# Attention stacks copied from SBUF to SBUF by DMA, in three buffers, with the batch loop unrolled

## The chip, the cores and the metric

The kernel runs on one core of a Trainium2 chip. The metric is the device time of one execution in microseconds (us), the median over several runs; lower is better.

## What is computed

Two transformer layers on x of 8 batches x 256 tokens x 128 features, float32. The change touches the attention of the first layer alone:

```python
Q = einsum('bsd,hdk->hbsk', h, W_query)      # 16 heads of 8
K = einsum('bsd,hdk->hbsk', h, W_key)
V = einsum('bsd,hdv->hbsv', h, W_val)
attn  = softmax(einsum('hbqk,hbnk->hbqn', Q, K) / sqrt(8), axis=-1)
heads = einsum('hbqn,hbnv->hbqv', attn, V)
x = x + ga * einsum('bqhv,hve->bqe', heads, W_out)
```

Behind it come a mixture of experts, a linear attention and a soft mixture of slots (`experts`, `linear_attention`, `slots`); these stay as they are.

## The kernel before

`prepare` loads and splits weights, clears tiles and norms the first batch. `attention` then runs ten *windows* of 16 steps each; window b works on batch b (`front`), on the end of batch b-1 (`back`), on the output of batch b-2 (`tail`), and prepares batches b+1 and b+2 (`nxt`, `nxt2`). The order of the work in a window is written out by hand per engine, by the step number k; semaphores are counted up and each wait names the count. On PE, ACT and DVE the windows 2 to 5 are two turns of a loop (`windows`, line 384), the others are straight code; SP has them all as straight code.

A product of float32 accuracy is made of float32r parts, high and low. Each head has only 8 rows of Q and of K, so the kernel *stacks* them: 24 rows per head (high x high, high x low, low x high), four heads to a group, 96 rows for one matmul. `qs` (128 partitions x 4 groups x 256) holds the stacked Q, `kblk` (128 x 4 groups x 4 heads x 256) the stacked K in blocks, with zeros in the other heads' rows. Rows 96 to 127 hold the negated row maxima and the ones that add them.

How a batch's stacks come about, with lines of the kernel before:

- PE makes Q and K in `project` (lines 720 to 728, six matmuls into the PSUM tile `qk`), in window b-1 at step 3. ACT copies the high part, `high` (630, step 4); DVE subtracts the low part, `low` (490, step 5).
- SP writes both to a DRAM scratch tensor `stacks`: six DMAs of 128 KB (`write_stacks`, 432). Then it waits for all six, and for the last matmul of batch b-2 that reads the buffer (`need(sp, s["st_ps"], ...)`, 437), and reads back: four DMAs of 96 KB into `kblk` (440) and one of 384 KB into `qs` (441). There are two `qs` and two `kblk`.
- PE's first step of window b waits for these five (734).

A step of PE is `scores` (739: one matmul of 512 columns into one of two PSUM tiles `ring`) and `shifted` (762: two matmuls of 256 columns into one of two tiles `st`, with the maxima added; these run 11 steps behind and so reach into the next window). DVE takes the maximum of each `ring` tile (587), which frees it; ACT takes the exponential of each `st` tile (642), which frees that. Every fourth step PE multiplies with V (`products`, 774). `maxima` (752 on PE, 634 on ACT) brings the negated maxima into `qs`.

In the prologue SP does the same for batch 0 and then issues the loads of later weights; DVE writes the constant rows of the second `kblk` (612); POOL makes low parts (405).

Of the kernel before, what the change touches and what calls it, by code (L numbers as in the profile page):

```python
# [13 lines left out]
P = 128  # L14
# [4 lines left out]
HB = 4  # L19
HG = H // HB  # L20
STACK = 3 * DK
M_ROW = HB * STACK
# [20 lines left out]
def row_constants():  # L43

    rows = np.zeros((P, HG, HB), np.float32)
    for g, i in itertools.product(range(HG), range(HB)):
        r = M_ROW + (g % 2) * 2 * HB + 2 * i
        rows[r:r + 2, g, i] = 1.0
    return np.ascontiguousarray(rows)
# [30 lines left out]
def network(nc, A, out):  # L80
    with ExitStack() as ctx:
# [20 lines left out]
        T["rows"] = sb("rows", [P, HG, HB])  # L102
# [30 lines left out]
        stacks = nc.dram_tensor("stacks", (2 * H * 3, DK, S), F32, kind="Internal").ap()  # L133
# [4 lines left out]
        with ExitStack() as held:  # L138
# [3 lines left out]
            T["qs"] = [hold(f"qs{i}", [P, HG, S], F32R) for i in range(2)]  # L142
            T["kblk"] = [hold(f"kblk{i}", [P, HG, HB, S], F32R) for i in range(2)]
# [3 lines left out]
            attention(nc, T, A, loads, gate_rows, stacks, sems)  # L147
# [11 lines left out]
def prepare(nc, T, A, loads, sems):  # L159

    with ExitStack() as own:
# [29 lines left out]
        with nc.Block() as block:  # L192
# [42 lines left out]
            def _(act):  # L235
# [7 lines left out]
                for a in range(2):  # L243
                    for j, w in enumerate((wq, wk)):
                        nc.scalar.activation(by_group(T["wqk_hi"][:, j, :].rearrange("p (h k) -> p h k", k=DK), a), by_row(w[:, :, :], a),
                                             ACT.Copy).then_inc(s["whi"], 1)
# [4 lines left out]
            def _(dve):  # L251
# [3 lines left out]
                for i in range(2):  # L255
                    nc.vector.memset(T["qs"][i][M_ROW:P, :, :].bitcast(F32), 0.0).then_inc(s["blocks"], 1)
                dve.wait_ge(s["rows"], 16)
                nc.vector.tensor_copy(T["kblk"][0][M_ROW:P, :, :, :], T["rows"][M_ROW:P, :, :].unsqueeze(3).to_broadcast([P - M_ROW, HG, HB, S])
# [4 lines left out]
                for a in range(2):  # L263
                    for j, w in enumerate((wq, wk)):
                        hi, lo = (by_group(T[name][:, j, :].rearrange("p (h k) -> p h k", k=DK), a) for name in ("wqk_hi", "wqk_lo"))
                        nc.vector.tensor_tensor(lo, by_row(w[:, :, :], a), hi.bitcast(F32), ALU.subtract).then_inc(s["wlo"], 1)
# [47 lines left out]
def attention(nc, T, A, loads, gate_rows, stacks, sems):  # L314
# [3 lines left out]
    with ExitStack() as own:  # L318
        def tmp(name, shape, dt=F32):
# [37 lines left out]
                 ["ht_ps", "ht", "ht_hi", "ht_lo", "v_ps", "v", "qk_ps", "qk_hi", "qk_lo", "stack_out", "stack", "max",  # L357
                  "s_ps", "nm_hi", "nm", "mt_ps", "mt", "st_ps", "pt", "pv", "us", "ut_ps", "rec", "o",
                  "ot_ps", "ots", "xo", "x1", "blocks"], own)
# [10 lines left out]
        STACK_OUT, STACK_IN = 6 * 16, (HB + 1) * 16  # L370
# [13 lines left out]
        def windows(eng, window):  # L384

            for b in (0, 1):
                window(b, b % 2)
            with eng.Fori(0, (B - 4) // 2) as turn:
                window(2 * turn + 2, 0, True)
                window(2 * turn + 3, 1, True)  # L390
            for b in range(B - 2, B + 2):
                window(b, b % 2)
# [7 lines left out]
        with nc.Block() as block:  # L400
            @block.gpsimd
            def _(pool):
# [6 lines left out]
                low(1, 1)  # L409
                pool.wait_ge(loads["wo"], 16)  # L410
# [13 lines left out]
            def _(sp):  # L424
                def write_stacks(b):

                    need(sp, s["stack"], STACK_IN * b)
                    rows = stacks[:, :, :].rearrange("(k h c) d s -> k c h d s", k=2, c=3)
                    for kind, c, name in ((0, 0, "qk_hi"), (1, 0, "qk_hi"), (0, 2, "qk_hi"), (1, 1, "qk_hi"), (0, 1, "qk_lo"), (1, 2, "qk_lo")):
                        src = qk_lo if name == "qk_lo" else qk_hi  # L430
                        sp.wait_ge(s[name], b + 1)
                        sp.dma_start(rows[kind, c], src[:, kind, :].bitcast(F32)).then_inc(s["stack_out"], 16)

                def read_stacks(b, par):

                    sp.wait_ge(s["stack_out"], STACK_OUT * (b + 1))
                    need(sp, s["st_ps"], 16 * (b - 1))
                    rows = stacks[:, :, :].rearrange("(k g i c) d s -> k i (c d) g s", k=2, g=HG, i=HB)
                    for i in range(HB):
                        sp.dma_start(kblk[par][i * STACK:(i + 1) * STACK, :, i, :].bitcast(F32), rows[1, i]).then_inc(s["stack"], 16)  # L440
                    sp.dma_start(qs[par][0:M_ROW, :, :].bitcast(F32),
                                 stacks[0:3 * H, :, :].rearrange("(g n) d s -> (n d) g s", g=HG)).then_inc(s["stack"], 16)

# [4 lines left out]
                def window(b, par, inner=False):  # L448
# [33 lines left out]
            def _(dve):  # L482
# [3 lines left out]
                def low(b):  # L486

                    dve.wait_ge(s["qk_hi"], b + 1)
                    need(dve, s["stack_out"], STACK_OUT * b)
# [82 lines left out]
                def window(b, par, inner=False):  # L572
# [3 lines left out]
                    for k, (g, qt, ip) in enumerate(STEPS):  # L576
# [28 lines left out]
                        if isinstance(b, int) and b >= B:  # L605
# [6 lines left out]
                nc.vector.tensor_copy(kblk[1][M_ROW:P, :, :, :], T["rows"][M_ROW:P, :, :].unsqueeze(3).to_broadcast([P - M_ROW, HG, HB, S])  # L612
                                      ).then_inc(s["blocks"], 1)
# [1222 lines left out]
```

## Time and profile before

| | us |
|---|---|
| median of 3 runs (range) | 633.62 (630.82 to 635.31) |
| the profiled execution | 636.39 |
| its span, first to last instruction | 634.6 |
| PE busy in the span | 519.4 (82%) |
| DVE busy | 400.2 (63%) |
| ACT busy | 298.4 (47%) |
| mean granted PE clock, share of full speed | 0.933 |

The span is what the profile covers; 1.8 us of the execution's time lie outside it. Busy shares are means over stages with different limits, so a stage is read by itself.

### The profile page before, as it was taken

The numbers are of one execution on the slowest core, as the hardware profiler recorded it, in microseconds if no ns is written. First come the engines' busy times: TensorE is split into PE (matmuls) and PEld (weight loads), VectorE is DVE, ScalarE is ACT, GpSimd is POOL, SyncE is SP. The second block draws the span as 40 slices with busy tenths as digits, with TensorE's granted clock in tenths as the row PEclk, the third lists the DMA queues.
The fourth block names the chain that finished last, engine by engine and source line by source line (L and its number), as shares of the span: only waits on it lengthen the run. The fifth ranks groups of instructions, "written<-read, shape, count | busy, mean of one in ns | idle before, by whom it ended". The sixth has DMA issues, their size and how long they took to land. (4 is left out here: it accounts for less than half of the span.)

```text
span 634.6 us, 9376 instructions
## 1 busy us (share of the span) xinstructions
PE 519.4 (82%) x3098; PEld 409.7 (65%) x3098; DVE 400.2 (63%) x1065; ACT 298.4 (47%) x513; POOL 150.5 (24%) x171
## 2 busy tenths in 40 slices
PE   2348889899986579889999999768736899999985
PEld 2235667666654458678777788456625788888874
DVE  7437877788777466786976867346633565555541
ACT  1106666667675335547446554322302344555452
POOL 4411110100000026454554556502111111111000
PEclk9999998999999589999999999668956899999999
DMA  9363333233221000000000000000000000000002
GB/s 205 91 179 85 97 100 99 64 88 95 56 78 56 18 0 2 0 0 2 0 2 2 0 1 2 0 1 0 2 0 1 0 2 1 0 0 2 2 7 60
DMA packets 34077, 22.16 MB, mean 35 GB/s; under 512 B 12699, under 2 KB 32757, under 8 KB 34037
## 3 DMA queue, kind: packets, MB, share of 16 engines
q1 hardware_dynamic: 27266, 21.45, 12.4%
q10 hardware_dynamic: 6770, 0.21, 0.6%
q8 instruction: 21, 0.34, 0.2%
q14 instruction: 20, 0.16, 0.1%
HBM read 14.29 MB, written 7.36 MB: 34 GB/s over the span
## 5 line engine op out<-in xcount | busy, mean ns | idle before, releaser
L587 DVE TENSOR_REDUCE a_mx<-a_ring 128x2 f32<-128x512 f32 x128 | 86.2, 686 | 36.2 <-PE a_ring L739 36.1
L954 POOL TENSOR_TENSOR e_aw_lo<-e_aw,e_aw_hi 128x512 fp32r<-128x512 f32 x68 | 88.4, 1307 | 67.7 <-ACT e_aw_hi L1105 67.6
L642 ACT ACTIVATE a_pt<-a_st 128x512 f32<-128x512 f32 x128 | 74.8, 596 | 39.4 <-PE a_st L762 38.4
L739 PE MATMUL a_ring<-a_kblk,a_qs 96*128 96x512 f32 x128 | 64.5, 510 | 21.4 <-DMA a_qs<-stacks 18.5
L1032 DVE TENSOR_TENSOR e_su<-e_sg,e_u 128x512 f32<-128x512 f32 x68 | 46.5, 684 | 37.8 <-PE e_u L1163 23.0
L1100 ACT ACTIVATE e_sg<-e_g 128x512 f32<-128x512 f32 x68 | 40.4, 594 | 52.4 <-PE e_g L1163 52.2
L762 PE MATMUL a_st<-a_qs,a_kblk 128*128 128x256 f32 x256 | 55.8, 300 | 1.2 <-ACT a_qs L634 1.2
L1105 ACT ACTIVATE e_aw_hi<-e_aw 128x512 fp32r<-128x512 f32 x68 | 42.4, 627 | 26.0 <-DVE e_aw L1041 24.4
L762 PEld LDWEIGHTS a_st<-a_qs,a_kblk 128*128 128x128 f32 x256 | 47.7, 196 | 10.3 <-ACT a_qs L634 3.4
L739 PEld LDWEIGHTS a_ring<-a_kblk,a_qs 96*128 96x128 f32 x128 | 25.9, 204 | 40.2 <-DVE a_mx L587 16.9
L1041 DVE TENSOR_TENSOR e_aw<-e_su,e_w 128x512 f32<-128x512 f32 x64 | 43.9, 688 | 8.2 <-POOL e_aw_lo L954 1.5
L64 POOL TENSOR_TENSOR veps<-mv,eps 128x2 f32<-128x2 f32 (+1 forms) x24 | 5.7, 236 | 135.6 <-DVE mv L58 135.5
L774 PE MATMUL a_u<-a_pt,a_vaug 128*32 128x256 f32 x512 | 34.3, 385 | 0.0
L1731 PE MATMUL s_mb<-w,s_hid 128*128 128x128 f32 x256 | 30.0, 275 | 0.7 <-ACT s_hid L1697 0.7
L1181 PE MATMUL e_y<-e_aw_hi,down_hi 128*128 128x512 f32 x68 | 27.4, 403 | 3.2 <-POOL e_aw_lo L954 3.2
L1731 PEld LDWEIGHTS s_mb<-w,s_hid 128*128 128x128 f32 x256 | 29.2, 192 | 1.1 <-ACT s_hid L1697 1.1
L1161 PE MATMUL e_u<-e_h_hi,gu_hi 128*128 128x512 f32 x68 | 28.1, 414 | 1.8 <-DVE e_su L1032 1.6
L1161 PE MATMUL e_g<-e_h_hi,gu_hi 128*128 128x512 f32 x68 | 28.7, 423 | 0.0
L1163 PE MATMUL e_g<-e_h_hi,gu_lo 128*128 128x512 f32 x68 | 27.6, 405 | 0.0
L1162 PE MATMUL e_u<-e_h_lo,gu_hi 128*128 128x512 f32 x68 | 27.5, 404 | 0.0
L1163 PE MATMUL e_u<-e_h_hi,gu_lo 128*128 128x512 f32 x68 | 27.5, 404 | 0.0
L1162 PE MATMUL e_g<-e_h_lo,gu_hi 128*128 128x512 f32 x68 | 27.3, 402 | 0.0
(318 smaller groups left out, 1173.7 us busy)
## 6 DMA issues: line engine op xcount, KB each, us to landing
stacks<-a_qk_hi SPq DMA_DIRECT2D x32, 128.0 KB, 2.4
a_kblk<-stacks SPq DMA_DIRECT2D x32, 96.0 KB
a_qs<-stacks SPq DMA_DIRECT2D x8, 384.0 KB
stacks<-a_qk_lo SPq DMA_DIRECT2D x16, 128.0 KB, 2.4
out_dram<-x SPq DMA_DIRECT2D x1, 896.0 KB, 4.6
p_wmod<-in_L_wmod_dram SPq DMA_DIRECT2D x2, 384.0 KB
wln_b<-n_L_ffn_expert_gate_dram SPq DMA_DIRECT2D x1, 512.0 KB, 11.0
raw<-n_L_ffn_expert_gate_dram SPq DMA_DIRECT2D x1, 512.0 KB, 9.0
```

The source lines that it names most:

```text
L587: nc.vector.tensor_reduce(mx[:, qt, g, 2 * ip:2 * ip + 2], ring[k % 2][:, :, :], AX.X, ALU.max).then_inc(s["max"], 1)
L642: nc.scalar.activation(pt[:, g % 2, nt, 2 * ip:2 * ip + 2, :], st[k % 2][:, :, :], ACT.Exp, scale=ATTN_SCALE).then_inc(s["pt"], 1)
L739: nc.tensor.matmul(ring[k % 2][:, :, :].rearrange("p a n -> p (a n)"), qs[par][0:M_ROW, g, qt * P:(qt + 1) * P], kblk[par][0:M_ROW, g, 2 * ...
L762: last = nc.tensor.matmul(st[k % 2][:, a, :], kblk[par][:, g, 2 * ip + a, nt * P:(nt + 1) * P], qs[par][:, g, :], start=True, stop=True)
L954: nc.gpsimd.tensor_tensor(aw_lo[:, n % HL, :], aw[:, n % AW, :], aw_hi[:, n % HL, :].bitcast(F32), ALU.subtract).then_inc(s["aw_lo"], 1)
L1032: nc.vector.tensor_tensor(su[:, n % SU, :], sg[:, n % 2, :], u_ps[n % 2][:, :], ALU.mult).then_inc(s["su"], 1)
L1041: nc.vector.tensor_tensor(aw[:, n % AW, :], su[:, n % SU, :], w_ps[p % 2][:, :], ALU.mult).then_inc(s["aw"], 1)
L1105: nc.scalar.activation(aw_hi[:, n % HL, :], aw[:, n % AW, :], ACT.Copy).then_inc(s["aw_hi"], 1)
L1161: nc.tensor.matmul(d, T["gu_hi"][:, j, p, :], x_hi, start=True, stop=False)
L1162: nc.tensor.matmul(d, T["gu_hi"][:, j, p, :], x_lo, start=False, stop=False)
L1163: nc.tensor.matmul(d, T["gu_lo"][:, j, p, :], x_hi, start=False, stop=True).then_inc(s[done], 1)
L1731: last = nc.tensor.matmul(mb[:, k * P:(k + 1) * P], hid[:, j, k * P:(k + 1) * P], T["w2"][:, j, :], start=(j == 0), stop=(j == HC - 1))
```

## The change

1. `stacks`, `write_stacks` and `read_stacks` go. Each batch's stacks are made by 15 DMAs straight from `qk_hi` and `qk_lo` into `qs` and `kblk` (`stack_copy`, `COPIES`): three of 128 KB into `qs`, twelve of 32 KB into 8 partitions of `kblk`. For that the weights' columns are put in another order (`by_digit`, `by_head`), the 96 rows are ordered part by part instead of head by head, and `kblk` is laid out head before group.
2. Three `qs` and three `kblk` instead of two. SP waits for batch b-2's matmuls before it fills batch b+1's buffer, where it waited for batch b-1's. The third `kblk` is cleared by POOL and gets its constant rows from DVE in the prologue of `attention`; the third `qs` gets one more DVE memset in `prepare`.
3. In the prologue SP issues nine of batch 0's copies and ACT six.
4. The loop over windows 2 to 5 is unrolled on PE, ACT and DVE.
5. `project` moves from step 3 to 2, `high` from 4 to 3, `low` from 5 to 4; second `heads` from 2 to 3, second `output` from 3 to 5, `outputs_transposed` from 6 to 7 and its copy on ACT from 7 to 8.

```diff
-STACK = 3 * DK
-M_ROW = HB * STACK
+STACK = HB * DK
+M_ROW = 3 * STACK
+DEEP = 3
...
-            T["qs"] = [hold(f"qs{i}", [P, HG, S], F32R) for i in range(2)]
-            T["kblk"] = [hold(f"kblk{i}", [P, HG, HB, S], F32R) for i in range(2)]
+            T["qs"] = [hold(f"qs{i}", [P, HG, S], F32R) for i in range(DEEP)]
+            T["kblk"] = [hold(f"kblk{i}", [P, HB, HG, S], F32R) for i in range(DEEP)]
...
+        def by_digit(w, a):
+            return w.rearrange("p (i d f a) -> p a i d f", i=HB, d=DK, a=2)[:, a]
+        def by_head(w, a):
+            return w.rearrange("p (f i a) d -> p a i d f", i=HB, a=2)[:, a]
...
+        COPIES = [("qk_hi", 0, i) for i in (None, *range(HB))] + [("qk_hi", 1, i) for i in (None, *range(HB))] + [("qk_lo", 2, i) for i in (None, *range(HB))]
+        def stack_copy(eng, b, name, n, i):
+            src = qk_lo if name == "qk_lo" else qk_hi
+            eng.wait_ge(s[name], b + 1)
+            if i is None:
+                c = (0, 2, 1)[n]
+                eng.dma_start(qs[b % DEEP][c * STACK:(c + 1) * STACK, :, :].bitcast(F32), src[:, 0, :].bitcast(F32)).then_inc(s["stack"], 16)
+            else:
+                r = n * STACK + i * DK
+                eng.dma_start(kblk[b % DEEP][r:r + DK, i, :, :].bitcast(F32),
+                              src[i * STACK:(i + 1) * STACK, 1, :].bitcast(F32)).then_inc(s["stack"], 16)
...
                 low(1, 1)
+                nc.gpsimd.memset(kblk[2][0:M_ROW, :, :, :].bitcast(F32), 0.0).then_inc(s["zero"], 1)
                 pool.wait_ge(loads["wo"], 16)
...
                     if nxt:
-                        write_stacks(b + 1)
-                        read_stacks(b + 1, 1 - par)
-                write_stacks(0)
-                read_stacks(0, 0)
+                        need(sp, s["st_ps"], 16 * (b - 1))
+                        if b + 1 == 2:
+                            sp.wait_ge(s["zero"], 1)
+                        for name, n, i in COPIES:
+                            stack_copy(sp, b + 1, name, n, i)
+                for name, n, i in COPIES:
+                    if i not in (2, 3):
+                        stack_copy(sp, 0, name, n, i)
...
-                        if tail and k == 3:
+                        if nxt and k == 4:
+                            low(b + 1)
+                        if tail and k == 5:
                             output(b - 2, 1)
-                        if nxt and k == 5:
-                            low(b + 1)
...
-                nc.vector.tensor_copy(kblk[1][M_ROW:P, :, :, :], T["rows"][M_ROW:P, :, :].unsqueeze(3).to_broadcast([P - M_ROW, HG, HB, S])
-                                      ).then_inc(s["blocks"], 1)
+                for k in range(1, DEEP):
+                    nc.vector.tensor_copy(kblk[k][M_ROW:P, :, :, :], T["rows"][M_ROW:P, :, :].unsqueeze(3).to_broadcast([P - M_ROW, HB, HG, S])
+                                          ).then_inc(s["blocks"], 1)
...
                 high(0)
+                for name, n, i in COPIES:
+                    if i in (2, 3):
+                        stack_copy(act, 0, name, n, i)
                 modulated(1, 1)
```

SP's queue, from the first scratch write of batch 2 to the last read (before): SP fills the buffers of one batch with this piece; a name like `a_qs<-stacks` is destination and source of the DMA.

```order
L432 DMA stacks<-a_qk_hi 16x8x256 [waits p_vinit,p_blocks]
L432 DMA stacks<-a_qk_hi 16x8x256 [waits p_vinit] x3
L432 DMA stacks<-a_qk_lo 16x8x256 [waits p_zero] x2
L440 DMA a_kblk<-stacks 24x4x256 [waits p_f_rstd,p_rows]
L440 DMA a_kblk<-stacks 24x4x256 x3
L441 DMA a_qs<-stacks 96x4x256
```

The same piece of SP's queue now, for batch 3:

```order
L404 DMA a_qs<-a_qk_hi 32x4x256 [waits p_vinit,p_f_veps]
L407 DMA a_kblk<-a_qk_hi 8x4x256 [waits p_vinit] x4
L404 DMA a_qs<-a_qk_hi 32x4x256 [waits p_vinit]
L407 DMA a_kblk<-a_qk_hi 8x4x256 [waits p_vinit] x4
L404 DMA a_qs<-a_qk_lo 32x4x256 [waits p_zero]
L407 DMA a_kblk<-a_qk_lo 8x4x256 [waits p_zero] x4
```

Eleven DMAs in two rounds, the second behind a wait for the first and for PE's `shifted` (the two semaphores in the row of the first L440), have become fifteen in one round; they wait only for ACT's and DVE's results and, in the first row, for a matmul count that lies one batch further back.

PE's queue in window 2 before, from step 2 to step 4 (register instructions of the loop stand between the matmuls; `a_qk` is `project`, `a_mb<-ident,a_us` the second `heads`):

```order
L762 MATMUL a_st<-a_qs,a_kblk 128x256 x2
L785 ISA
L787 MATMUL a_mb<-ident,a_us 128x128 x2
L738 REGISTER_ALU
L739 MATMUL a_ring<-a_kblk,a_qs 128x512
L306 REGISTER_ALU
L762 MATMUL a_st<-a_qs,a_kblk 128x256 x2
L725 MATMUL a_qk<-a_ht_hi,wqk_hi 128x256
```

The same place now, with all six matmuls of `project`:

```order
L768 MATMUL a_st<-a_qs,a_kblk 128x256 x2
L731 MATMUL a_qk<-a_ht_hi,wqk_hi 128x256
L732 MATMUL a_qk<-a_ht_lo,wqk_hi 128x256
L733 MATMUL a_qk<-a_ht_hi,wqk_lo 128x256
L731 MATMUL a_qk<-a_ht_hi,wqk_hi 128x256
L732 MATMUL a_qk<-a_ht_lo,wqk_hi 128x256
L733 MATMUL a_qk<-a_ht_hi,wqk_lo 128x256
L745 MATMUL a_ring<-a_kblk,a_qs 128x512
L768 MATMUL a_st<-a_qs,a_kblk 128x256 x2
L793 MATMUL a_mb<-ident,a_us 128x128 x2
```

`project` now stands ahead of step 3's pair of `scores` and `shifted`, and `heads` behind it; the register instructions of the loop are gone.

## Rows read from the trace of the kernel before

**Rows 1.** Busy time by stretch: windows 0, 3, 5 and 7.
```profile
core 0: us, PE busy (x) PEld busy (x) DVE busy (x) ACT busy (x) POOL busy (x), PEclk, DMA share, GB/s
39.79:56.30 16.51, 13.80 (x40) 9.38 (x40) 13.39 (x28) 6.07 (x10) 3.98 (x4) 1.00 0.59 175
...
93.32:112.99 19.67, 17.81 (x138) 13.36 (x139) 14.81 (x33) 12.76 (x24) 1.62 (x3) 0.91 0.30 82
...
130.95:148.32 17.37, 16.52 (x138) 11.95 (x138) 14.32 (x32) 12.32 (x24) 1.35 (x3) 1.00 0.33 91
...
166.13:181.88 15.75, 15.51 (x130) 10.95 (x131) 12.07 (x24) 10.82 (x20) 0.00 (x0) 1.00 0.04 10
```

**Rows 2.** Waits of PE in windows 0 to 7: total us, times, longest.
```profile
PE a_ring L739 <- DMA a_qs<-stacks: 18.5, 8, 9.8
...
PE a_st L762 <- ACT a_qs L634: 1.2, 6, 0.3
```

**Rows 3.** Timeline of SP in window 5: start, us, operation.
```profile
136.66 2.47 SPq L432 DMA_DIRECT2D stacks<-a_qk_hi  x4
...
142.92 1.55 SPq L440 DMA_DIRECT2D a_kblk<-stacks  x4
144.52 0.36 SPq L441 DMA_DIRECT2D a_qs<-stacks  x1
```

**Rows 4.** The tile stacks: DMA issue ns, min/median/max, and time to landing.
```profile
L432 SPq DMA_DIRECT2D stacks<-a_qk_hi x32: 523/600/617, 28.0 to 155.8; - x32
L440 SPq DMA_DIRECT2D a_kblk<-stacks x32: 296/375/1065, 33.8 to 161.8; - x32
...
L441 SPq DMA_DIRECT2D a_qs<-stacks x8: 359/359/461, 35.5 to 162.2; - x8
...
DMA to landing us min/median/max: 2.3/2.4/3.5
```

**Rows 5.** Timeline of PE and ACT in window 5, around `project`.
```profile
134.66 0.50 PE L762 MATMUL a_st<-a_qs,a_kblk 128*128 128x256 f32 x2 [0.16 <-ACT a_qs L634]
135.00 0.28 PE L725 MATMUL a_qk<-a_ht_hi,wqk_hi 128*128 128x256 f32 x1
...
134.64 1.24 ACT L642 ACTIVATE a_pt<-a_st 128x512 f32<-128x512 f32 x2
135.99 0.60 ACT L630 ACTIVATE a_qk_hi<-a_qk 128x512 fp32r<-128x512 f32 x1
```

**Rows 6.** Timeline at the end of window 3.
```profile
111.21 1.07 ACT L642 ACTIVATE a_pt<-a_st 128x512 f32<-128x512 f32 x2
...
111.57 0.56 DVE L512 TENSOR_SCALAR a_nm<-a_mx 128x16 fp32r<-128x16 f32 x1
...
112.99 0.49 PE L739 MATMUL a_ring<-a_kblk,a_qs 96*128 96x512 f32 x1 [1.73 <-DMA a_qs<-stacks]
```

**Rows 7.** Timeline of the prologue of attention and of SP's queue behind it.
```profile
27.39 0.60 ACT L630 ACTIVATE a_qk_hi<-a_qk 128x512 fp32r<-128x512 f32 x1 [2.54 <-PE a_qk L727]
28.01 2.54 SPq L432 DMA_DIRECT2D stacks<-a_qk_hi  x4
...
29.25 2.29 DVE L612 CAST a_kblk<-rows 32x4096 fp32r<-32x4096 f32 x1
...
31.09 1.03 POOL L405 TENSOR_TENSOR a_ht_lo<-a_ht,a_ht_hi 128x256 fp32r<-128x256 f32 x1 [4.50 <-ACT a_ht_hi L625]
...
35.45 0.36 SPq L441 DMA_DIRECT2D a_qs<-stacks  x1
...
39.79 1.22 PE L739 MATMUL a_ring<-a_kblk,a_qs 96*128 96x512 f32 x2 [9.83 <-DMA a_qs<-stacks]
...
42.64 0.44 SPq L474 DMA_DIRECT2D a_slot<-n_L_ffn_slot_embeds_dram  x1
```

**Rows 8.** Timeline of prepare: a DVE cast beside POOL memsets.
```profile
1.56 6.52 DVE L254 CAST ones_r<-ones 128x128 fp32r<-128x128 f32 x1 [1.56 <-POOL ident L217]
...
4.33 3.51 POOL L226 MEMSET a_kblk<- 96x4096 f32 x1
```

More of the change, by code:

```diff
@@ L43, in row_constants @@
 def row_constants():
-    rows = np.zeros((P, HG, HB), np.float32)
+    rows = np.zeros((P, HB, HG), np.float32)
     for g, i in itertools.product(range(HG), range(HB)):
         r = M_ROW + (g % 2) * 2 * HB + 2 * i
-        rows[r:r + 2, g, i] = 1.0
+        rows[r:r + 2, i, g] = 1.0
     return np.ascontiguousarray(rows)
@@ L101, in network @@
         T["eps"] = sb("eps", [P, 8])
-        T["rows"] = sb("rows", [P, HG, HB])
+        T["rows"] = sb("rows", [P, HB, HG])
         T["wo"] = sb("wo", [P, D])
@@ L254, in _ @@
                 nc.vector.tensor_copy(T["ones_r"][:, :], T["ones"][:, :]).then_inc(s["const"], 1)
-                for i in range(2):
+                for i in range(DEEP):
                     nc.vector.memset(T["qs"][i][M_ROW:P, :, :].bitcast(F32), 0.0).then_inc(s["blocks"], 1)
                 dve.wait_ge(s["rows"], 16)
-                nc.vector.tensor_copy(T["kblk"][0][M_ROW:P, :, :, :], T["rows"][M_ROW:P, :, :].unsqueeze(3).to_broadcast([P - M_ROW, HG, HB, S])
+                nc.vector.tensor_copy(T["kblk"][0][M_ROW:P, :, :, :], T["rows"][M_ROW:P, :, :].unsqueeze(3).to_broadcast([P - M_ROW, HB, HG, S])
                                       ).then_inc(s["blocks"], 1)
@@ L356, in attention @@
         s = sems("a", [c + "_" + n for c in "nf" for n in NORM_SEMS] +
-                 ["ht_ps", "ht", "ht_hi", "ht_lo", "v_ps", "v", "qk_ps", "qk_hi", "qk_lo", "stack_out", "stack", "max",
+                 ["ht_ps", "ht", "ht_hi", "ht_lo", "v_ps", "v", "qk_ps", "qk_hi", "qk_lo", "stack", "max",
                   "s_ps", "nm_hi", "nm", "mt_ps", "mt", "st_ps", "pt", "pv", "us", "ut_ps", "rec", "o",
-                  "ot_ps", "ots", "xo", "x1", "blocks"], own)
+                  "ot_ps", "ots", "xo", "x1", "blocks", "zero"], own)
         later = sems("w", ["tr", "hi", "lo", "sh_ps", "sh", "sh_lo", "sq", "ss", "sn", "snm", "sr", "slot_n", "slot_ps", "se_t",
@@ L382, in weight_rows, with windows @@
             return [(w[:, k, 4 * r:4 * r + 4, :] if k < 2 else w[:, 4 * r:4 * r + 4, :]).rearrange("p a b -> p (a b)") for w in both]
-        def windows(eng, window):
-            for b in (0, 1):
+        def windows(window):
+            for b in range(B + 2):
                 window(b, b % 2)
[L388 to L392, printed above, removed]
+        COPIES = [("qk_hi", 0, i) for i in (None, *range(HB))] + [("qk_hi", 1, i) for i in (None, *range(HB))] + [("qk_lo", 2, i) for i in (None, *range(HB))]
[9 more added lines that the diff above has]
+                              src[i * STACK:(i + 1) * STACK, 1, :].bitcast(F32)).then_inc(s["stack"], 16)
         def parts(b, inner):
@@ L424, in _ @@
             def _(sp):
[L425 to L442, printed above, removed]
                 def gates_onto(i, site, dst):
@@ L611, in _ @@
                 norm_vector_apply(nc, dve, s, "n", tiles(1), N, 1)
-                nc.vector.tensor_copy(kblk[1][M_ROW:P, :, :, :], T["rows"][M_ROW:P, :, :].unsqueeze(3).to_broadcast([P - M_ROW, HG, HB, S])
-                                      ).then_inc(s["blocks"], 1)
-                windows(dve, window)
+                for k in range(1, DEEP):
+                    nc.vector.tensor_copy(kblk[k][M_ROW:P, :, :, :], T["rows"][M_ROW:P, :, :].unsqueeze(3).to_broadcast([P - M_ROW, HB, HG, S])
+                                          ).then_inc(s["blocks"], 1)
+                windows(window)
             @block.scalar
@@ L633, in maxima @@
                     act.wait_ge(s["mt_ps"], 2 * b + half + 1)
-                    nc.scalar.activation(qs[par][M_ROW:M_ROW + MAXES, 2 * half:2 * half + 2, :],
+                    nc.scalar.activation(qs[b % DEEP][M_ROW:M_ROW + MAXES, 2 * half:2 * half + 2, :],
                                          ma[M_ROW:M_ROW + MAXES, 0:S].unsqueeze(1).to_broadcast([MAXES, 2, S]), ACT.Copy).then_inc(s["mt"], 1)
@@ L668, in window @@
                             maxima(b - 1, 1, 1 - par)
-                        if nxt and k == 4:
+                        if nxt and k == 3:
                             high(b + 1)
@@ L672, in window @@
                             products(b - 1, 0)
-                        if tail and k == 7:
+                        if tail and k == 8:
                             act.wait_ge(s["ot_ps"], b - 1)
@@ L697, in _ @@
                     act.dma_start(dst[:, :], src).then_inc(loads["weights"], 16)
-                windows(act, window)
+                windows(window)
             @block.tensor
@@ L761, in shifted @@
                     for a in range(2):
-                        last = nc.tensor.matmul(st[k % 2][:, a, :], kblk[par][:, g, 2 * ip + a, nt * P:(nt + 1) * P], qs[par][:, g, :],
+                        last = nc.tensor.matmul(st[k % 2][:, a, :], kblk[b % DEEP][:, 2 * ip + a, g, nt * P:(nt + 1) * P], qs[b % DEEP][:, g, :],
                                                 start=True, stop=True)
@@ L845, in window @@
                             maxima(b - 1, 1, nxt)
-                        if tail and k == 2:
+                        if nxt and k == 2:
+                            project(b + 1)
+                        if tail and k == 3:
                             heads(b - 2, 1)
-                        if nxt and k == 3:
-                            project(b + 1)
                         if front and k == 5:
                             values(b, par)
-                        if tail and k == 6:
+                        if tail and k == 7:
                             outputs_transposed(b - 2)
@@ L869, in _ @@
                 transposed(1)
-                windows(pe, window)
+                windows(window)
 def experts(nc, T, A, loads, sems):
```

28 lines of the change are left out of this document (13 added, 15 removed).

## The prediction

> **What bounds the kernel now.** I began with the table of stretches, cut at the first `scores` of each window [rows 1]. Windows 0 to 6 take 126.3 us together (39.79 to 166.13), 18.05 on average; window 7, which prepares no further batch, takes 15.75. In window 5 PE is busy for 16.52 of 17.37 us and DVE for 14.32, so PE is close to its limit; what is left over is waiting. The list of PE's waits says on what [rows 2]: 18.5 us, in 8 pieces, on the last DMA out of the scratch; the longest, 9.8 us, is the prologue, and the other seven are the window boundaries, 8.7 us or 1.25 each. Then I read SP's timeline [rows 3] to see why the boundary waits: in window 5, which starts at 130.95, the high parts are sent out at 136.66, the reads start at 142.92 only, since they wait for the writes and for batch b-1's last `shifted`, and the last read, 384 KB issued at 144.52, is in use at 148.32. So the path is: `project`, `high`, writes, the wait for the buffer, reads, `scores`. Windows 1 to 6 take 109.8 us (56.30 to 166.13); without six waits of 1.25 that is 102.3, and since window 3 stands out (below), the other five come to 16.9 each.
>
> **The direct copies, in a full window.** Removed are eleven DMAs in two dependent rounds, added fifteen in one. What they cost is SP's issue time and the landing of the last one. The trace has no copy from SBUF to SBUF. Its nearest rows are the writes, which read the same `qk_hi` (0.60 us of SP per issue), and the reads, which fill the same `kblk` (0.375, at most 1.065); landing is 2.4 us after issue, at most 3.5 [rows 4]. I take 0.60 for each of the fifteen, as the same source is the nearer likeness and this is also the dearer of the two medians, and 2.4 for landing. The low end is 3 x 0.60 + 12 x 0.375; the high end, 1.065 and 3.5, I keep for the range and the rivals.
>
> When may they start? In window 5 ACT starts `high` at 135.99, behind two exponentials (134.64 to 135.88), and SP goes at 136.66, 5.71 us into the window [rows 3, 5]. With `project` a step sooner, `high` comes behind the first of these exponentials, about 0.75 us earlier, so SP goes at 4.96. The last of fifteen issues begins 14 x 0.60 = 8.4 later and lands 2.4 after that: 15.8 us into the window, 13.3 at the low end. A window without its wait lasts 16.9. So the copies hide behind steps 4 to 15 of `scores` and `shifted` with 1.1 us to spare; if that cover is gone, each further 0.1 us per issue costs 1.4 us a window. The new wait on `st_ps` costs nothing: it counts batch b-2, whose matmuls end at step 10 of the window before. `qk_hi` and `qk_lo` are single tiles; `high` and `low` of the next batch wait until the copies have read them, which PE's own wait at the window's start has already ensured.
>
> What is late next? At the end of window 3 PE was ready at 111.26 (112.99 less the 1.73 it waited) [rows 6]. `scores` could go at once, but the next `shifted` needs an exponential that runs from 111.21 to about 111.8, and `scores` ahead of it takes until 111.6: 0.2 us is not recovered. DVE is in its negation until 112.35, half a us later than the first maximum would be wanted, but that maximum is needed only two `scores` later, behind `products`. So six boundaries give 6 x (1.25 - 0.2) = **6.3 us**.
>
 No row of this trace shows a copy of eight partitions, and the sum goes without it.
>
> **The prologue.** `high` of batch 0 ends at 27.99 and PE's first `scores` waited until 39.79 [rows 7]. Now SP issues nine copies and ACT six beside it, once each. By 0.60 SP's last begins 4.8 us after 28.01, by the low end (0.60 and 0.375) 3.7 us after; with 2.4 for landing that is 35.2 or 34.1. The middle, 34.6, is 5.2 us sooner: **5.2 us**. ACT's six issues push its next work, `modulated`, from 30.0 to about 31, which `project` needs only at step 2. DVE now writes constant rows twice, 2 x 2.29 from 29.25, done at 33.8: just hidden by the landing.
>
> **The first boundary.** SP is late there: from its last read of batch 0 to its last load 7.3 us go by (35.81 to 43.08) [rows 7], now from 32.1 to 33.4 on, so batch 1's copies begin at 39.3 to 40.7, their last is issued 5.9 to 8.4 later and lands at 47.6 to 51.5. Window 0 lasted 16.51 with about 1.1 of waiting, and would now end near 34.6 + 15.4 = 50.0. I count half of the wait: **0.5 us**.
>
> **The clock.** Window 3 took 19.67 with a granted clock of 0.91 where the others shown have 1.00 [rows 1]; less its wait of 1.73 it is 17.9, 1.0 more than the five. The stretch at half clock (0.53 from 94.9 to 98.4) began right after the longest boundary wait. Without the wait I expect it to go: **1.0 us**. It may come back elsewhere, so between 0 and 1.
>
> **The reorder and the rest.** With `project` ahead of step 3, its matmuls cover PE's wait for ACT's maxima (0.16 in window 5, 1.2 us in six pieces) [rows 2, 5]. The second `heads` and DVE's `output` move behind; both are wanted only at step 7. I take half, **0.6 us**. Unrolling removes register instructions; windows in the loop and outside it had the same length of 16.9, so nothing. The extra DVE memset in `prepare` stands ahead of a DVE wait that ended on a POOL memset anyway: nothing. The column order of the weights changes small ACT and DVE instructions by a fraction of a us at most.
>
> **Sum.** 6.3 + 5.2 + 0.5 + 1.0 + 0.6 = 13.6 us. From the profiled execution's 636.4 that leaves 622.8. That execution was 2.8 us above the median of the runs shown, 633.6, so on the scale of the medians I forecast 620.0.
>
> **Rivals.**
> *POOL takes the port first (like the forecast, less 2.4).* In `prepare` a DVE cast of 128x128 took 6.52 us, until POOL's memsets had ended, where one of 32x4096 takes 2.29: the two exclude each other [rows 7, 8]. The third `kblk` now has POOL's memset of 3.5 us beside DVE's second cast. If POOL asks before the first cast ends at 31.54, as its `low` did at 31.09, low and memset may run to 35.6 and the second cast to 37.9, and the first maximum, due at 35.5, comes 2.4 later: 622.4. ACT's issues of 0.42 us or more bring POOL's request behind 31.54, which I hold likelier. The Trainium skill (the same page, section "SBUF: two separate sides") calls this an exclusive lock that goes to whichever starts first; the rows agree, and by that the request times decide.
>
> *The copies land late, and the wait stays.* If an issue from SBUF into eight partitions takes 0.75 us, the last lands at 4.96 + 10.5 + 2.4 = 17.9, and a window is as good as before (18.05): 7 x 0.15 = 1 us, with 3.4 us in the prologue (28.01 + 8 x 0.75 + 2.4 = 36.4) and 0.6 for the reorder: 5 us, 628.6. For it: nothing in the trace bounds the new form. Against it: both nearest medians are below 0.68, where the wait would just be hidden.
>
> *Slower: SP's queue becomes the limit of a window.* The same mechanism at a higher price: a window cannot be shorter than 7.36 + 14 issues. From about 0.8 us per issue it is longer than 18.05 by more than the prologue gains. At 1.065, the longest issue in rows 4, a window is 22.3 us, 7 x 4.2 = 29 us more, less 0.9 in the prologue: 662. Against it: 1.065 is one case of 32.
>
> **How the numbers follow.** Forecast 0.60, POOL first 0.16, late landing 0.17, slower 0.07. What a measurement of this kernel can tell from no change is about 1%, 6.3 us: faster means below 627.3. Forecast and POOL first lie below it, and so does a third of the late cases (between 0.68 and 0.75 us): 0.82. The rest of the late cases and the mildest slow ones are within 1%: 0.12. Slower: 0.06. The range runs from 614 (all stalls and the clock recovered in full, prologue 5.7, low issue price, and a median that lies 3 lower) to 628 (late landing nearly in full).
>
> **What would show it.** Right: in the list of PE's waits no boundary wait on a DMA of more than 0.3 us; first `scores` at 34 to 35.5; windows 1 to 6 at 16.5 to 17.2 each; SP's copies done 13 to 16 us into a window. Wrong: an issue above 0.68 us on SP, a DMA still ending PE's wait at each window start, or windows of over 17.5 that wait on DVE or ACT instead.

## The result, and the profile after

The changed kernel takes 628.68 us in the median (625.09 to 631.19, 20 runs), the kernel before in the same measurement 636.29 (630.82 to 641.89, 20 runs): a ratio of 0.9875, with an interval of 0.9856 to 0.9895. It is faster, as forecast, but by 1.25% instead of 2.1%, and 628.68 lies just beyond the range. The profiled executions differ by as much: spans of 634.6 and 626.7 us. Cut at the first `scores` of each window, the 7.9 us are these (the forecast's terms beside them):

| stretch | before | after | difference | forecast |
|---|---|---|---|---|
| to the first `scores` | 39.79 | 35.75 | -4.04 | -5.2 |
| window 0 | 16.51 | 17.77 | +1.26 | -0.5 |
| windows 1 to 6 | 109.83 | 103.36 | -6.47 | -7.9 (6.3 + 1.0 + 0.6) |
| window 7 and all behind it | 468.47 | 469.82 | +1.35 | 0 |

The table of stretches after (us, busy time and count of each engine, granted clock, DMA share, GB/s), windows 0, 2, 3 and 5, to be held against [rows 1]:

```profile
core 0: us, PE busy (x) PEld busy (x) DVE busy (x) ACT busy (x) POOL busy (x), PEclk, DMA share, GB/s
35.75:53.52 17.77, 14.50 (x41) 9.58 (x41) 14.31 (x26) 5.33 (x9) 4.54 (x5) 1.00 0.46 123
...
70.58:88.00 17.42, 16.27 (x139) 11.86 (x139) 14.91 (x34) 12.63 (x25) 1.62 (x3) 1.00 0.14 48
88.00:104.95 16.95, 16.27 (x138) 11.90 (x138) 14.40 (x32) 12.23 (x24) 1.43 (x3) 1.00 0.14 47
...
121.90:139.36 17.46, 16.26 (x139) 11.88 (x139) 15.19 (x35) 12.95 (x25) 1.80 (x4) 1.00 0.14 46
```

The granted clock is 1.00 in all of them: the dip of window 3 is gone. But the boundary waits, which were to fall to 0.2, are there still. PE's waits in windows 0 to 7, as in [rows 2]:

```profile
engine line waited for: us in total, times, longest us
PE a_ring L745 <- DMA a_kblk<-a_qk_lo: 13.1, 7, 7.3
PE a_ma L758 <- DVE a_nm L516: 1.8, 1, 1.8
```

7.3 of the 13.1 are the prologue; the other six, 5.8 us, are the starts of windows 2 to 7 (0.65 to 1.22 each), now on the last copy of the low part. The second line is new, and belongs to window 0. SP's timeline in window 3 (88.00 to 104.95), as [rows 3] has it of before, and PE at its end:

```profile
start us, us, engine line op out<-in xcount [idle before <-releaser]
92.84 0.59 SPq L404 DMA_DIRECT2D a_qs<-a_qk_hi  x1
93.48 2.81 SPq L407 DMA_DIRECT2D a_kblk<-a_qk_hi  x4
96.33 0.59 SPq L404 DMA_DIRECT2D a_qs<-a_qk_hi  x1
96.97 2.81 SPq L407 DMA_DIRECT2D a_kblk<-a_qk_hi  x4
99.83 0.59 SPq L404 DMA_DIRECT2D a_qs<-a_qk_lo  x1
100.47 2.81 SPq L407 DMA_DIRECT2D a_kblk<-a_qk_lo  x4
...
104.95 0.50 PE L745 MATMUL a_ring<-a_kblk,a_qs 96*128 96x512 f32 x1 [0.65 <-DMA a_kblk<-a_qk_lo]
```

SP starts 4.84 us into the window (forecast 4.96). It then issues without a pause for 10.4 us; the last issue begins at about 102.60 (100.47 + 3 x 0.71), and PE goes 2.35 later (forecast 2.4). 4.84 + 9.76 + 2.35 = 16.95 is the window: SP's queue now sets its length. The issues by form (minimum, median, maximum in ns), to be held against [rows 4]:

```profile
L407 SPq DMA_DIRECT2D a_kblk<-a_qk_hi x60: 663/671/1246, 27.2 to 151.1; - x60
L404 SPq DMA_DIRECT2D a_qs<-a_qk_hi x16: 593/594/761, 26.5 to 147.7; - x16
```

The copies into `qs` cost what was taken, 0.59; those into 8 partitions of `kblk` cost 0.67, and with the gap 0.71 from one to the next.

### The profile page after: what moved, and what is told of

Its sections match the earlier page's. It is cut to its first block and busy times, and to the rows that moved or that the text cites. A ratio compares the mean times of both kernels' runs of the same rounds, so it can differ in the third digit from the quotient of the medians.

```text
span 626.7 us, 9096 instructions
## 1 busy us (share of the span) xinstructions
PE 520.1 (83%) x3098; PEld 410.5 (65%) x3098; DVE 402.4 (64%) x1067; ACT 297.8 (48%) x513; POOL 155.9 (25%) x172
## 5 line engine op out<-in xcount | busy, mean ns | idle before, releaser
L745 PE MATMUL a_ring<-a_kblk,a_qs 96*128 96x512 f32 x128 | 63.6, 502 | 15.2 <-DMA a_kblk<-a_qk_lo 13.1
L1737 PEld LDWEIGHTS s_mb<-w,s_hid 128*128 128x128 f32 x256 | 29.2, 192 | 1.1 <-ACT s_hid L1703 1.1
```

The lines of the kernel that those rows point to most:

```text
L745: nc.tensor.matmul(ring[k % 2][:, :, :], qs[b % DEEP][0:M_ROW, g, qt * P:(qt + 1) * P], kblk[b % DEEP][0:M_ROW, 2 * ip:2 * ip + 2, g, :], ...
L1737: last = nc.tensor.matmul(mb[:, k * P:(k + 1) * P], hid[:, j, k * P:(k + 1) * P], T["w2"][:, j, :], start=(j == 0), stop=(j == HC - 1))
```

## The experiments

**e3: the old order of steps with the direct copies.** Steps 2, 3, 4 go back to 3, 4, 5; `heads`, `output` and `outputs_transposed` too.

```diff
-                        if nxt and k == 2:
+                        if nxt and k == 3:
                             project(b + 1)
```

> The changed kernel with the whole old order: project at step 3, high at 4, low at 5, the second heads, output and outputs_transposed back. Theory 1: SP starts 0.75 us later, so windows 1 to 6 grow by 0.75 each, to 17.6 to 18.2: 4.5 us slower than the changed kernel. My prediction's view (the reorder is worth 0.6 us in all, as PE's cover for a short wait): about the same total as the changed kernel.

631.75 us (628.94 to 634.41), ratio 0.9916 (0.9883 to 0.9950). Without the order the change still gives 0.84% of its 1.25. A window ends as in the changed kernel, by the copies; SP only starts later in it:

```profile
113.46 0.59 SPq L404 DMA_DIRECT2D a_qs<-a_qk_hi  x1
...
125.55 0.50 PE L745 MATMUL a_ring<-a_kblk,a_qs 96*128 96x512 f32 x1 [0.91 <-DMA a_kblk<-a_qk_lo]
```

**e8: the new order alone, in the kernel before** (scratch, two buffers, loop).

```diff
-                        if nxt and k == 3:
+                        if nxt and k == 2:
                             project(b + 1)
```

> The kernel before, through the DRAM scratch and two deep, with nothing but the new order of steps (project, high and low one step sooner, the second heads and output one later). Theory (the order moves the whole chain that ends at the boundary, as between the changed kernel and the run with direct copies in the old order, 0.75 us per window): windows 1 to 6 shorter by about 0.75 each where they wait for the scratch, 4 to 5 us in all, ratio 0.992 to 0.994. Rival, as predicted (the order is worth 0.6 us in all): ratio 0.999. Third: the reads also wait for the batch before to be finished with the buffer, so an earlier write gains nothing: ratio 1.000 and boundary waits as before (1.25).

629.88 us (629.33 to 634.36), ratio 0.9904 (0.9867 to 0.9941). The order alone gives 0.96%, most of what the whole change gives; the predicted 0.6 us is refuted. (The parts do not add up: 0.96 and 0.84 alone, 1.25 together, each of the two uncertain by about 0.35. In the profiles both lose the dip of window 3.) SP's timeline of e8 in the window from 89.37, and PE at its end, show how:

```profile
94.62 2.60 SPq L432 DMA_DIRECT2D stacks<-a_qk_hi  x4
97.27 1.25 SPq L432 DMA_DIRECT2D stacks<-a_qk_lo  x2
100.83 1.84 SPq L440 DMA_DIRECT2D a_kblk<-stacks  x4
102.72 0.36 SPq L441 DMA_DIRECT2D a_qs<-stacks  x1
...
106.86 0.49 PE L739 MATMUL a_ring<-a_kblk,a_qs 96*128 96x512 f32 x1 [1.19 <-DMA a_qs<-stacks]
```

From SP's first issue to the next window's start 12.24 us go by through the scratch, and 12.11 in the fence of the changed kernel by fifteen direct copies. Over windows 1 to 6 of the four profiles, with this stretch called the chain:

| | starts of SP, sum | chains, sum | six windows |
|---|---|---|---|
| before: scratch, old order | 35.8 | 74.0 | 109.83 |
| e8: scratch, new order | 29.6 | 74.0 | 103.56 |
| e3: direct, old order | 34.2 | 74.2 | 108.45 |
| after: direct, new order | 29.2 | 74.1 | 103.36 |

The chains are equally long, eleven transfers in two rounds or fifteen in one, but by coincidence: they do not wait for the same thing. Through the scratch an earlier start of SP gains nothing by itself, because the reads wait longer for PE's last `shifted` of batch b-1 than for the writes. In the window of e8 the last write, issued at about 97.90, has landed by 100.3 (2.4 later, as in [rows 4]), and the reads go at 100.83, just behind that `shifted` (100.35 + 0.40); in [rows 3] the writes have landed by 142.2, the `shifted` ends at 142.85 and the reads go at 142.92. PE in e8, then SP's waits in windows 1 to 6, of before and of e8:

```profile
100.35 0.40 PE L762 MATMUL a_st<-a_qs,a_kblk 128*128 128x256 f32 x2
```
```profile
SPq L306 <- PE a_st L762: 14.5, 6, 2.6
```
```profile
SPq L306 <- PE a_st L762: 14.9, 6, 2.8
```

So in the kernel before the order helps because PE's own steps get shorter: the reads start about 11.5 us into a window of e8 and 12.0 before (13.1 in window 3, at the lower clock; once, in window 6 of before, the writes were the later). The theory's time came true, its reason did not: the third guess had the reads' wait right, but not that PE would end it sooner. With the direct copies and a third buffer SP does not wait for that `shifted` any more, and there its start does set the end: the order gives 0.8 us a window (e3 against after). Against the scratch in the same order the direct copies gain nothing in the windows (103.56 and 103.36). What they did gain, 2.5 us, is in the prologue. Unrolling the loop saved PE nothing that shows: e8 keeps the loop, and PE is busy for 16.28 us in its window 3, 16.27 in that of after.

**e1: eleven copies.** One copy of the low part into `qs`, none into `kblk`.

```diff
-[("qk_lo", 2, i) for i in (None, *range(HB))]
+[("qk_lo", 2, None)]
```

> Left out: the four copies per batch of the low part of K into kblk (the scores lose that correction); 11 copies per batch instead of 15. Theory 1 (SP's issue time is the limit: a window is the start of the copies, 4.84 us into it, plus 14 issues of about 0.70, plus 2.4 landing = 16.95): the chain is 2.8 us shorter, 14.1, the DMA waits at the boundaries go, and windows 1 to 6 fall to what they have now without the wait, 16.1 to 16.3 (103.4 us together becomes 97 to 98), total 5 to 7 us less than the changed kernel, with another 1.4 us in the prologue. Rival (the wait hides another one, of ACT or DVE, that ends almost as late): windows stay at 16.8 or more, with the same gap put down to ACT or DVE.

623.03 us (621.68 to 624.21), ratio 0.9760 (0.9696 to 0.9824). No boundary waits on a DMA any more, and windows 2 to 6 are 16.57 to 16.65 long; window 3:

```profile
84.97:101.60 16.63, 16.33 (x140) 11.86 (x139) 14.71 (x34) 12.58 (x25) 1.62 (x3) 1.00 0.13 42
```

So four issues fewer on SP free the boundary, and what bounds a window then is about 16.6.

**e4: the copies into 32 partitions instead of 8**, the same number and bytes, other rows.

```diff
-                eng.dma_start(kblk[b % DEEP][r:r + DK, i, :, :].bitcast(F32),
+                r = n * STACK
+                eng.dma_start(kblk[b % DEEP][r:r + STACK, i, 0, :].bitcast(F32),
```

> The twelve copies into kblk are given another form of the same 32 KB: 32 source partitions of 1 KB to 32 destination partitions of 1 KB, instead of to 8 partitions of 4 KB; kblk then holds the wrong rows, so the scores are not the attention's (left out: the block form of K), the times of all engines are as before. If the dear issue (0.67 us, where 0.59 is the one into qs) comes from the destination of 8 partitions: 0.59 or less, 12 x 0.08 = 1 us less of SP per batch, boundary waits 0.9 us shorter or gone. If it is the price of any copy from SBUF to SBUF of this size: 0.67 and nothing moves.

620.63 us in one run. Its issues by form:

```profile
L408 SPq DMA_DIRECT2D a_kblk<-a_qk_hi x60: 518/590/1694, 27.3 to 145.5; - x60
L404 SPq DMA_DIRECT2D a_qs<-a_qk_hi x16: 606/607/692, 26.6 to 141.9; - x16
```

0.59 instead of 0.67: the 0.08 us come from the eight-partition form of the destination. Fifteen issues take 9.54 us (88.64 to 98.18) instead of 10.44, and the waits shrink to 0.2 to 0.5 at three boundaries of the six, none at the others. The landing is shorter too. Where PE still waits for the last copy, it goes 1.88 to 1.92 after that copy's issue begins (at about 131.80 below); in the changed kernel it is 2.33 to 2.35 each time:

```profile
129.90 2.50 SPq L408 DMA_DIRECT2D a_kblk<-a_qk_lo  x4
...
133.68 0.50 PE L746 MATMUL a_ring<-a_kblk,a_qs 96*128 96x512 f32 x1 [0.20 <-DMA a_kblk<-a_qk_lo]
```

So the eight-partition form costs some 0.45 us at the landing beside its 0.08 per issue.

**e2 and e7: the preparation earlier still**, at steps 1, 2, 3 (e2) and 0, 1, 2 (e7; with it the two other edits of e6).

```diff
-                        if nxt and k == 2:
+                        if nxt and k == 1:
                             project(b + 1)
```

> project at step 1, high at 2, low at 3; else the changed kernel. Theory 1: SP starts 0.7 to 0.8 us sooner in the window, and windows 1 to 6 shrink by 0.65 to 0.8 each, until the wait is used up (0.65 in the shortest, 1.2 in the longest): 4 to 5 us in all. Rival (landing or another engine, not SP's start, sets the boundary): windows unchanged within 0.2 us.

> As the run before, with project, high and low two steps sooner than in the changed kernel (steps 0, 1 and 2). Theory: if copies that are hidden gain nothing more, the time is the same as with steps 1, 2, 3 (ratio about 0.976, windows 1 to 6 at 16.0 to 16.4). Rival (the matmuls of project come before the maxima of the batch in work and hold up scores or DVE at the start of the window): windows 0.3 to 0.8 longer, ratio 0.979 to 0.985.

e2: 624.99 us (623.44 to 626.91), ratio 0.9786 (0.9723 to 0.9849); e7: 628.15 us (626.50 to 631.97), 0.9856 (0.9764 to 0.9947). One window of each, in the columns of the table of stretches, and the start of e7's on PE:

```profile
105.98:122.94 16.96, 16.67 (x140) 11.89 (x139) 14.53 (x34) 12.68 (x25) 1.62 (x3) 1.00 0.15 49
```
```profile
88.43:105.71 17.28, 16.72 (x140) 11.92 (x139) 14.55 (x34) 12.76 (x25) 1.63 (x3) 1.00 0.14 47
```
```profile
105.71 0.47 PE L746 MATMUL a_ring<-a_kblk,a_qs 96*128 96x512 f32 x1
106.46 0.50 PE L769 MATMUL a_st<-a_qs,a_kblk 128*128 128x256 f32 x2 [0.28 <-ACT a_pt L646]
...
110.66 0.51 PE L769 MATMUL a_st<-a_qs,a_kblk 128*128 128x256 f32 x2 [0.27 <-ACT a_qs L638]
```

The DMA waits fall to 0.42 at most at the starts of windows 2 to 7 (e2) or are gone (e7), but six windows together are not shorter: 103.1 us in e2, with one at a granted clock of 0.90, and 103.4 in e7, as after. PE's own work has grown instead: it is busy for 16.5 to 16.9 us in windows 2 to 6 of e2 and for 16.6 to 16.7 in e7, where after has 16.2 to 16.3. In e7 the rows show a part of it, as its rival had it: with `project` so early, `shifted` waits for ACT's exponential in the first step and for ACT's maxima in the third. What the rest waits for stays open. So does where e2 gains: its ratio, with its whole interval, lies below that of after, but its profile, of the slowest of its four runs, shows no shorter windows 1 to 6.

**e5: POOL's multiplication of the output weights moved** behind the second negation of batch 0's maxima, against the new wait of window 0:

```diff
-                pool.wait_ge(loads["wo"], 16)
...
+                    if b == 2:
+                        pool.wait_ge(s["nm"], 2)
+                        pool.wait_ge(loads["wo"], 16)
```

> The changed kernel, but POOL's multiplication of the output weights (2.35 us, at 44.31) is moved behind the second maximum of batch 0, where DVE's small negation no longer asks for the port at the same time; POOL's loop over batches is written out for it. Theory (SP's queue sets where window 1 may begin, whatever happens inside window 0): PE's wait of 1.8 us for the negation goes from window 0, but the copies for batch 1 land only at about 52.9, so window 0 shrinks by about 0.6 us (17.8 to about 17.2) and a DMA wait of about 1.2 appears at its end; ratio to before about 0.987 (0.9875 less 0.001). Rival (window 0 is limited by this wait alone): window 0 falls to 15.9 and the whole by 1.8 us, ratio about 0.9847.

628.65 us (626.94 to 629.54), ratio 0.9849 (0.9765 to 0.9932): not to be told from after. Window 0 falls from 17.77 to 16.84 (37.29 to 54.13), and a DMA wait of 1.31 stands at its end, as the theory had it: the copies of batch 1 were the next limit.

**e6: steps 1, 2, 3, the multiplication moved, and SP's weight loads behind batch 1's copies.**

```diff
+                window(0, 0)
                 sp.dma_start(gate_rows, T["g_rows"][:, :]).then_inc(loads["rows"], 16)
...
-                for b in range(B + 2):
+                for b in range(1, B + 2):
```

> Three edits together on the changed kernel: project, high and low of the next batch one step sooner still (steps 1, 2 and 3), the multiplication of the output weights moved as in the run before, and SP's weight loads issued behind the copies for batch 1. Theory (the end of SP's fifteen copies sets the boundary until PE's own work does): no DMA wait of over 0.5 us at any boundary, the first included, windows 1 to 6 at 16.0 to 16.4 us, window 0 at 15.5 to 16; ratio about 0.976 (the run with the early steps alone had 0.9786 and a wait of 1.98 at the first boundary). Rival (the end of batch 7, not the boundaries, or the weight loads, now limits): the time stays at 0.979 or the weights' wait comes out behind the attention, ratio 0.979 to 0.985.

626.05 us (623.87 to 627.56), ratio 0.9797 (0.9715 to 0.9879), as the rival had it. Window 0 is 15.39 and waits for no copy at its end, but the loads now stand ahead of batch 2's copies, and window 1 takes 18.42 with a wait of 1.83. The queue's delay was moved, not removed.

**e9: all fifteen copies, in another order and with two waits.** The nine that the first `scores` reads go first; the second `scores` waits for the six of heads 2 and 3.

```diff
-        COPIES = [("qk_hi", 0, i) for i in (None, *range(HB))] + ...
+        COPIES = [(name, n, i) for part in ((None, 0, 1), (2, 3)) for name, n in (("qk_hi", 0), ("qk_hi", 1), ("qk_lo", 2)) for i in part]
...
+                    if k == 1:
+                        pe.wait_ge(s["stack2"], STACKED2 * (b + 1))
```

> The changed kernel with all fifteen copies, but in another order and on two semaphores: first the nine that the first scores of a batch reads (rows of all three kinds for heads 0 and 1), then the six for heads 2 and 3, for which the second scores waits. Theory (the boundary waits only for the end of SP's fifteen issues, 12.1 us after SP starts): the nine are there about 4.1 us sooner, the six one scores later (about 0.8 us of cover), so the boundary waits of 0.65 go and those of 1.2 fall to about 0.4; windows 1 to 6 at 16.4 to 16.8 as in the run with eleven copies (16.6), ratio 0.980 to 0.983. Rival (the window is then limited by something else, maxima or exponentials, at 16.9): the time stays at 0.986 to 0.988.

625.80 us (623.84 to 629.67), ratio 0.9838 (0.9767 to 0.9909). No boundary wait on a DMA is left, neither at the first `scores` nor at the second, and windows 1 to 6 take 99.4 us. By its time alone e9 can't be told from after.

**e10: e9 with the multiplication moved.**

> As the run before, with POOL's multiplication of the output weights moved behind the second maximum of batch 0. Theory: the wait of 1.8 us for the negation goes from window 0, and since the first nine copies for batch 1 now end at about 49 instead of 53, window 0 falls from 17.8 to about 16.2, where moving the multiplication alone gave 0.9; another 0.9 to 1.5 us, ratio 0.978 to 0.981. Rival (the copies for batch 1 end too late in any case): window 0 at 16.8 as with the multiplication alone.

623.70 us (620.93 to 624.25), ratio 0.9780 (0.9717 to 0.9843): of the kernels that leave nothing out the lowest, and its interval lies, like that of e2, wholly below that of after. The windows of e10, from window 0 on:

```profile
37.71:53.56 15.85, 14.34 (x41) 10.02 (x41) 12.22 (x26) 5.53 (x9) 2.18 (x4) 1.00 0.52 135
53.56:69.92 16.36, 16.15 (x132) 11.48 (x131) 13.13 (x29) 11.80 (x23) 3.68 (x4) 1.00 0.15 50
69.92:86.56 16.64, 16.36 (x141) 11.90 (x139) 14.69 (x34) 12.57 (x25) 1.61 (x3) 1.00 0.14 49
86.56:103.22 16.66, 16.38 (x140) 11.89 (x139) 14.68 (x34) 12.56 (x25) 1.61 (x3) 1.00 0.15 51
```

Windows 1 to 6 take 99.5 us (53.56 to 153.09), 3.8 less than after, and windows 2 to 6 are as long as with eleven copies. Window 0 lost 1.9. PE is busy for 16.36 of 16.64: it is the bound now. The 0.3 left is `shifted` waiting for an exponential, which the forecast had as 0.2 that is not recovered.

**e11: two stacks instead of three.**

```diff
-DEEP = 3
+DEEP = 2
...
-                        need(sp, s["st_ps"], 16 * (b - 1))
+                        need(sp, s["st_ps"], 16 * b)
```

> The changed kernel with two stacks instead of three: SP's copies for the next batch wait until the last shifted of the batch before has read the buffer, which ends at step 10 of the window. Theory: SP starts at about 11 us into a window instead of 4.84, and with 12.1 from SP's first issue to the window's end, windows 1 to 6 last about 23 instead of 17.2: some 35 us more, 655 to 668. Rival (the reads of one round are short enough to hide, as in the kernel before, whose reads started 12 us into the window): 630 to 640.

681.1 us in one run, more than the theory's 668. Two of its windows:

```profile
105.35:130.46 25.11, 17.88 (x138) 12.60 (x138) 14.78 (x33) 12.57 (x24) 1.62 (x3) 0.84 0.10 32
130.46:156.57 26.11, 18.89 (x138) 13.52 (x138) 14.79 (x33) 12.78 (x24) 1.61 (x3) 0.83 0.09 31
```

In the first of them SP starts 13.02 us into the window (118.37) and the chain is 12.09, so 25.1. The theory had 11 for the start; that holds in window 1 (11.23), before the first long wait. It left out the clock: behind waits of 7.2 to 7.7 us PE is granted 0.82 to 0.84 over the windows and is busy for 17.9 to 19.3 us instead of 16.3 with the same matmuls, so the `shifted` that frees the buffer ends later. Without the third buffer the direct copies lose some 52 us against after; through the scratch, where only the reads, 2 us of issues at the chain's end, waited for that `shifted`, windows with two buffers took 17 to 20 us.

## Why the prediction was right or wrong

*The boundary waits (6.3 us): the step that failed is the price of an issue and what it hides behind.* I took 0.60 for each of the fifteen issues, "as the same source is the nearer likeness"; twelve of them cost 0.71. e4 shows that the destination of 8 partitions makes the difference. The start of SP (4.96 forecast, 4.84) was right. So was the landing (2.4, 2.35), but by luck: it was read from the writes to the scratch, and the same bytes into 32 partitions land in 1.88 (e4). So the copies land at 16.95 instead of 15.8. In two of the six windows one issue took 1.19 and 1.25 us, in a third SP paused for 0.45 between two, and the landing is another 0.5 later.

*The path of before was read with one step too many.* "`project`, `high`, writes, the wait for the buffer, reads" has the writes in it; they had landed some 0.7 us before the reads went (142.2 and 142.92, see e8), and the wait for the buffer set the reads.

*The reorder (0.6 us) was undersized, and in two ways.* Its mechanism, that `project` covers PE's wait for ACT's maxima, fits, but half of 1.2 us in six pieces is too little: PE's own work fell from the 16.9 "without its wait" to 16.3 (104.95 - 0.65 - 88.00; e8 has 17.49 - 1.19 = 16.3), where e3, in the old order, has 16.8 (18.21 less its wait of 1.40). That is about 0.5 us in each window. Through the scratch it comes out of the window by way of the `shifted`. With the direct copies it is hidden behind SP's queue; there SP's earlier start comes out instead, which the forecast had as room for the copies and not as a gain. The landing at 16.95 would have just been hidden behind 16.9; against 16.3 it is late. That is the forecast's threshold of 0.68 us per issue, passed by little and met by a faster PE. The two errors nearly cancel, by luck: boundaries, clock and reorder were to give 7.9 and gave 6.5.

*The rival of the late landing* (0.75 per issue, 628.6) named the cause. That its time equals the measured 628.68 is luck: it takes 5 us off a median of 633.6, 1 in the windows and 3.4 in the prologue, where 7.6 came off one of 636.3. The median of before over 20 runs is 2.7 above that of the three that the forecast started from, so 2.7 of the 8.7 us between 620.0 and 628.68 are the starting point's.

*The clock (1.0 us) held here:* no window of after, nor any of e8, is below full clock. Where it falls changes from profile to profile, though: e3 has 0.75 in window 0 and 0.96 in window 1, e2 0.90 in window 1 behind its longest boundary wait (1.98), e5 0.91 in window 6 behind its longest (1.46). That is the pattern the forecast read from window 3 of before, but no rule: e6 has 1.00 behind a wait of 1.83.

*The prologue (5.2 us) was oversized.* ACT and SP in the prologue after, to be held against [rows 7]:

```profile
25.87 0.60 ACT L633 ACTIVATE a_qk_hi<-a_qk 128x512 fp32r<-128x512 f32 x1 [2.54 <-PE a_qk L733]
26.49 0.69 SPq L404 DMA_DIRECT2D a_qs<-a_qk_hi  x1
26.50 3.63 ACTq L407 DMA_DIRECT2D a_kblk<-a_qk_hi  x4
30.17 1.40 ACTq L407 DMA_DIRECT2D a_kblk<-a_qk_lo  x2
31.78 1.42 SPq L407 DMA_DIRECT2D a_kblk<-a_qk_lo  x2
35.75 1.22 PE L745 MATMUL a_ring<-a_kblk,a_qs 96*128 96x512 f32 x2 [7.31 <-DMA a_kblk<-a_qk_lo]
```

From the end of `high` to the first `scores` 9.28 us go by (26.47 to 35.75), before 11.80: 2.5 us gained. The last of SP's nine issues begins 6.0 us after the first (31.78 + 0.71), where the forecast had 3.7 to 4.8, since they take 0.67 to 0.77 each; and `scores` goes 3.3 after it begins instead of 2.4. The eight-partition form is most of this too: in e4 the same fifteen copies take 7.61 us from `high` to `scores` (26.57 to 34.18). The other 1.5 us of this stretch is no part of the change: `high` of batch 0 started at 25.87 to 26.38 in six of the thirteen profiles and at 27.25 to 27.89 in the other seven, and e8, with the prologue of before, had 26.04.

*The first boundary (0.5 us) has the wrong sign.* DVE and POOL in window 0 after:

```profile
44.31 2.35 POOL L429 TENSOR_TENSOR wo_b<-wo_b,wo 128x1024 f32<-128x1024 f32 x1 [7.37 <-DMA wo_b<-gate_rows]
...
44.38 2.30 DVE L514 TENSOR_SCALAR a_nm<-a_mx 128x16 fp32r<-128x16 f32 x1
...
46.95 0.69 PE L758 MATMUL a_ma<-ident,a_nm 128*128 128x128 f32 x2 [1.75 <-DVE a_nm L516]
```

A negation that takes 0.17 in e10 takes 2.30 here, until POOL's multiplication has ended. The attention and the weight loads had moved against one another, and the two now met in full; before, the same negation took 0.64, until the multiplication's end. The Trainium skill (SBUF — State Buffer, section "SBUF: two separate sides") has DVE and POOL exclude each other on a shared port; these rows agree. So the rival of the port found the right rule at the wrong place: in the prologue, where it looked, POOL's memset (33.43) began only after DVE's two casts (27.73 to 32.23), as the forecast had it. The rule on eight partitions in the Trainium skill (the same page, section "Door 1: The DMA port swizzle"), by which the prediction estimated a landing 0.5 later, agrees in size with e4: 2.33 to 2.35 into 8 partitions, 1.88 to 1.92 into 32. Whether the ports are the reason, no run here shows.

*The rest, +1.35 us,* is within the scatter of the profiles: from the start of window 7 to the end it is 467.0 to 471.5 us in the thirteen.

*Slower by SP's queue* did not come, though SP's queue is the limit of a window, as that rival said: at 0.71 us per issue it is one of 17 us, not of 22.

## What to carry to other kernels

Compare the whole chain, from the first issue to the landing, by the old way and the new one, before counting a wait as gone: fewer rounds with more issues can be just as long. Where an instruction waits for two things, ask which comes last, since only that one's earlier end gains: the reads out of the scratch waited for PE and not for the writes. Split a transfer's wait by what its first reader needs, and order the issues by it (e9): that hid the copies at little cost to PE, where moving work earlier hid them too but made PE's own steps longer (e2, e7). When a stage starts at another time, look for what it then meets on a shared port.

## What was not expected of the hardware

An issue on SP costs by its form: 0.67 us for 32 KB into 8 partitions, 0.59 for the same bytes into 32, and 0.59 for 128 KB into 32, so the bytes do not tell; and into 8 partitions the last copy is in use 2.33 us after its issue, into 32 after 1.88. Two of the 90 issues into `kblk` on SP took 1.19 and 1.25 us for no reason that the profile shows. ACT's first issue, made at the same time as SP's, took 1.45 to 1.46 us in each of the ten profiles with the eight-partition form, and 0.61 in e4; why stays open.
